# GpSimd waits for its indirect gathers after every five columns of a chunk

### What is the reference?

```python
# L0: graph attention, twice (3 heads, then 1)
e = leaky_relu(alpha_s[src] + alpha_d[dst], 0.2)
p = exp(e - segment_max(e, dst)[dst])
out = segment_sum(h[src] * (p / segment_sum(p, dst)[dst])[:, :, None], dst)
# L1: graph convolution, twice
out = segment_sum(h[src] * (dinv[src] * dinv[dst])[:, None], dst) + b
# L2: sheaf layer
xs, xd = x[src], x[dst]         # householder maps F_s, F_d of an MLP of both
out = x - zeros.at[src].add(msg_s) - zeros.at[dst].add(msg_d)
# L3: tensor product
m = silu(einsum('ei,ej,ijh->eh', x[dst], edge_attr, W)) @ W_lin
agg = segment_sum(m, src)
# each layer: x = layernorm(x + layer(x))
```

### What does the change do?

In all five gather stages GpSimd now waits, before each fifth column of a chunk but the first, until all the gathers issued so far in this chunk have landed. A gather adds 16 to `got[b]` when it lands; `GRP` is 5. The other indirect DMAs of the kernel are as before.

```diff
-def gather_column_loop(g, k, i, j, b, table, G, stage, staged, freed, credit, got, index, count=CH):
+def gather_column_loop(g, k, i, j, b, table, G, stage, staged, freed, credit, got, index, count=CH, pace=False):
 
     g.wait_ge(freed[b], (j + 1) * credit)
     g.tensor_copy(stage[b][:, 0:count], index[:, bass.ds(i * CH, count)]).then_inc(staged[b], 1)
     g.wait_ge(staged[b], j + 1)
     g.nop(nofuse=True)
     for t in range(count):
+        if pace and t % GRP == 0 and t:
+            g.wait_ge(got[b], j * (16 * count) + 16 * t)
+            g.nop(nofuse=True)
         g.indirect_dma_start(out=G[b][:, t, :], out_offset=None, in_=table,
                              in_offset=bass.IndirectOffsetOnAxis(ap=stage[b][:, t:t + 1], axis=0)
                              ).then_inc(got[b], 16)
...
# g1g, g2g
-                    g, k, i, j, b, table, G, stage, staged, stored, 32, got, k.src_i))
+                    g, k, i, j, b, table, G, stage, staged, stored, 32, got, k.src_i, pace=True))
# c1c, c2c
-                    g, k, i, j, b, table, G, stage, staged, stored, 16, got, k.src_i, PCH))
+                    g, k, i, j, b, table, G, stage, staged, stored, 16, got, k.src_i, PCH, True))
# se
-                    gather_column_loop(g, k, i, j, b, table, G, stage, staged, free, 1, got, k.src_i)
+                    gather_column_loop(g, k, i, j, b, table, G, stage, staged, free, 1, got, k.src_i, pace=True)
```

### What did one profiled run look like?

The page is one execution under the profiler, slowest core; times in us unless marked ns, Lnnn a source line. Parts: engine busy times, 40 slices in busy tenths (PEclk is TensorE's granted clock), DMA queues, the critical chain, the costliest instruction groups (busy, mean ns, idle before and its releaser), DMA issues. The chain is left out here.

```text
span 32197.7 us, 276513 instructions
## 1 busy us (share of the span) xinstructions
PE 13115.9 (41%) x71326; PEld 10005.3 (31%) x71326; DVE 15294.0 (48%) x32367; ACT 5709.1 (18%) x8901; POOL 21907.9 (68%) x20450
## 2 busy tenths in 40 slices
PE   2111100211111077775777253535344440766663
PEld 1111100111110066664666232323232230544442
DVE  3444438344442666774666343434444442444442
ACT  0000000000000045553555110101011110333330
POOL 5777750377776177775777677777777774777772
PEclk5555555555555588886888666667666665777775
DMA  3111113111111311111111100010000002000001
GB/s 55 16 16 14 16 10 136 28 27 27 27 27 19 138 36 36 35 33 24 36 36 36 19 14 12 11 14 11 14 12 14 12 11 60 18 15 15 15 11 57
DMA packets 1089090, 933.86 MB, mean 29 GB/s; under 512 B 580668, under 2 KB 1031892, under 8 KB 1063892
## 3 DMA queue, kind: packets, MB, share of 16 engines
q1 hardware_dynamic: 440100, 695.25, 7.4%
q0 software_dynamic: 646368, 201.76, 7.2%
q10 hardware_dynamic: 1872, 28.29, 0.2%
HBM read 497.08 MB, written 426.83 MB: 29 GB/s over the span
## 5 line engine op out<-in xcount | busy, mean ns | idle before, releaser
L494 POOL DMA_INDIRECT se_G<-tab,se_stage x3125 | 3322.5, 1063 | 1038.6 <-issue 1018.6
L494 POOL DMA_INDIRECT g1g_G<-tab,g1g_stage x3125 | 3143.4, 1006 | 1038.0 <-issue 1018.9
L1111 POOL DMA_INDIRECT messages<-pe_M,pe_rstage x2625 | 3207.8, 1222 | 859.8 <-issue 791.2
L494 POOL DMA_INDIRECT g2g_G<-tab,g2g_stage x3125 | 2949.0, 944 | 1038.2 <-issue 1019.2
L1111 POOL DMA_INDIRECT messages<-se_M,se_rstage x2625 | 2979.1, 1135 | 869.9 <-issue 792.5
L494 POOL DMA_INDIRECT c1c_G<-tab,c1c_stage x2125 | 2494.8, 1174 | 659.0 <-issue 640.1
L494 POOL DMA_INDIRECT c2c_G<-tab16b,c2c_stage x2125 | 2479.8, 1167 | 658.9 <-issue 640.0
L1526 PE MATMUL se_pTV<-ident,se_pair 128*32 128x128 f32 x3125 | 532.6, 310 | 4216.0 <-DVE se_pair L1433 4214.5
L712 PE MATMUL g1gh_acc<-g1gh_oh_hi,g1gh_oh_lo 128*128 128x100 bf16 x6250 | 634.3, 284 | 3485.9 <-DVE g1gh_oh_hi L693 3485.9
L1023 PE MATMUL g2gh_pB<-ident_b,src_lo 128*128 128x128 bf16 x2625 | 665.2, 286 | 3254.7 <-DVE rank L1016 3208.3
L1243 PE MATMUL c2cm_acc<-c2cm_hot,c2cm_part 128*128 128x512 f32 x6500 | 1606.3, 405 | 613.5 <-DVE c2cm_hot L1220 607.1
(11 more groups left out here) (600 smaller groups left out, 36638.3 us busy)
## 6 DMA issues: line engine op xcount, KB each, us to landing
scans<-g1w_W SPq DMA_DIRECT2D x25, 3187.5 KB, 10.0
c1cm_row<-match SPq DMA_DIRECT2D x500, 128.0 KB, 3.1
c2cm_row<-match SPq DMA_DIRECT2D x500, 128.0 KB, 3.1
edges<-g2g_G SPq DMA_DIRECT2D x25, 2062.5 KB
g2w_G<-edges SPq DMA_DIRECT2D x25, 2062.5 KB, 11.6
scans<-g2w_W SPq DMA_DIRECT2D x25, 2062.5 KB, 7.3
g1g_G<-tab,g1g_stage POOLq DMA_INDIRECT x3125
g2g_G<-tab,g2g_stage POOLq DMA_INDIRECT x3125
```

What stands on the lines that cost most here:

```text
L494: g.indirect_dma_start(out=G[b][:, t, :], out_offset=None, in_=table, in_offset=bass.IndirectOffsetOnAxis(ap=stage[b][:, t:t + 1], axis=0) ...
L1111: g.indirect_dma_start(out=view, in_=M[b][:, DC + t, :], in_offset=None, out_offset=bass.IndirectOffsetOnAxis(ap=stage[b][:, t:t + 1], axis=0)
```

### How fast was the old version?

| | before |
|---|---|
| time, median of 3 runs | 32238.56 us (32233.15 to 32241.86) |
| profiled execution, its own time | 32199.52 us |
| span of the profiled execution | 32197.7 us |
| GpSimd (POOL) busy | 21907.9 us, 68% |
| VectorE (DVE) busy | 15294.0 us, 48% |
| TensorE (PE) busy | 13115.9 us, 41% |
| DMA packets, bytes | 1089090, 933.86 MB |

### What was expected?

The prediction took GpSimd to set the pace of all five changed stages. 2600 waits at about 1.9 us add 4940 us, less 150 us for fewer long gathers, giving 37030 us, range 36000 to 37700 us.

### Faster or slower?

The kernel now needs 14.9% more time.

The changed kernel takes 37035.04 us (median of 8 runs, 36990.7 to 37048.14) against 32237.6 us before (8 runs, the three of the table above among them): a ratio of 1.1487, with a 95% interval of 1.1475 to 1.15. It is slower by 4797 us. The profiled execution has a span of 37020.9 us, 4823.2 us more than before.

What follows compares the result with a forecast made beforehand.

Steps and rivals of the forecast that it cites:

- That the cost passes to the end whole: All five gather stages: GpSimd sets the pace, so whatever it adds comes out at the end nearly whole.
- The price of a wait, 1.9 us: Gather behind each of 2600 waits: 1.45 us flight plus 0.8 us start, less 0.33 us gap; 4940 us in all.
- The 150 us taken off: Long gathers, as in the matching stages: a waiting GpSimd meets fewer stretches with VectorE in the way; 150 us less.
- The sum: Whole kernel: 4940 us added by 2600 waits, less 150 us for fewer long gathers, giving 37030 us.
- The rival: Long gathers come from a crowded queue, pacing cures all (about 1500 us), waits hide: 30700 us; chance of faster 0.02.

### Why was the prediction right, and which of its terms were off?

**The main cause.** The kernel became slower by 4797 us (ratio 1.1487) because GpSimd sets the pace of all five gather stages (attention `g1g` and `g2g`, convolution `c1c` and `c2c`, sheaf `se`), and each of 2600 new waits leaves it idle for the rest of the flight of the last gather to land, and then until the next one starts: 2.20 to 2.42 us by stage, where the ordinary gap between gathers is 0.30 us. Idle time before the gathers rose by 1156 + 1185 + 1141 + 846 + 818 = 5147 us, which is 1.98 us a wait. Three runs show that it is the flight: with a wait at the same places for all but the gather issued last, the slowdown was 3.8% in place of 14.9%; with a wait that its gather had met long before, there was none (0.9941, against 0.9943 for the same kernel with no waits); and with a wait every 25 columns, 450 in all, it was 802 us, 1.78 us each.

**That the cost passes to the end whole.** The prediction read this from GpSimd's busy and idle time, which filled the stages, and from VectorE's wait for the gathers. It held: the five stages grew by 4780 of the 4823 us of the span, and VectorE waited 653 us longer in the stage where it had waited least.

**The price of a wait, 1.9 us.** It was put together from the flight that is left (2.4 us from issue to landing less the gather's own 0.95 us), the 0.8 us in which a gather starts behind the copy it waits for, and the ordinary gap of 0.33 us that falls away. Measured it is 1.98 us, and each part is near its forecast. The idle time at a wait is 2.28 us at the mean where 2.25 was forecast: the restart takes 0.74 us, an ordinary flight leaves 1.45 us, and some flights are longer, in the matching stages above all (2.42 us of idle time a wait in `c1c`) and at the first wait of a chunk of `g2g` (3.83 us). The gap that falls away is 0.30 us; the 0.33 us were a mean that also held one gap of 3.3 us a chunk, which stays. The rest is the rounding of 1.92 to 1.9. The Trainium skill (DMA: Bandwidth & Descriptors, Anatomy of one DMA) gives a fixed cost of about 2.0 us for a DMA issued from GpSimd and puts most of it down to the confirmation that the data has landed. The trace agrees in size: 2.4 us from issue to landing at the median, 2.1 us at the least. Without the waits the next gather starts 1.25 us after the last, so a flight is hidden behind the gathers that follow; with them a part of one lies open at every fifth.

**The 150 us taken off, because a waiting GpSimd meets less of VectorE's work.** This is the mis-sized term, and it had no working of its own: the gathers became shorter by 191 us in `c1c`, 137 in `c2c` and 16 in `se`, and longer by 9 in the two attention stages, 335 us in all. The direction was right, and the reason has support. With VectorE making 4 in place of 8 of the comparisons of a match and ScalarE the rest, the kernel without waits had a mean gather of 1050 in place of 1174 ns in `c1c`. The mean also falls as GpSimd idles more: 1165 ns with met waits, 1145 with 450 waits, 1108 with waits for four of each five, 1084 with the full waits. And in the traces the gathers of `c1c` that no instruction of VectorE overlaps go from 571 of 2125 before to 815 after, in `c2c` from 641 to 896. No run changed this overlap alone. The Trainium skill (SBUF — State Buffer, SBUF: two separate sides) describes a pair of ports that an instruction of VectorE in certain modes and one of GpSimd lock against each other for a whole instruction, and says that GpSimd cannot write the descriptors of its DMAs meanwhile. The trace agrees in that single gathers take 2.51 us where 0.94 is the rule, beside VectorE's comparisons; which of those hold the lock no run here shows.

**The sum.** 5147 - 335 us, and 32 us less idle time before the scatters of `se` (869.9 to 838.3 us), make 4780 us, where 4940 - 150 = 4790 was forecast. The predicted 37030 us lies 5 us from the measured time, and that closeness is luck: the waits were priced 207 us too low (4%) and the relief 185 us too low (less than half of what it was), and the two errors cancelled.

**The rival, that the long gathers come from a crowded queue which pacing cures (30700 us).** It fell. In `g1g` the mean gather stayed at 1006 ns and in `se` it went from 1063 to 1058 ns, the median landing stayed at 2.4 us, and where gathers became shorter they did so with VectorE's work.

### What carries over to other kernels?

When one engine issues short transfers one behind the other and sets the pace, a wait for the newest of them costs its remaining flight and the restart, times the number of waits; here 1.98 us beyond the ordinary gap, against 1.25 us from one gather to the next. If a stream must be held back, wait for transfers issued several places earlier, with a semaphore that only those signal: with a wait that had been met by the time it was reached, 2600 waits cost nothing that could be measured. Before a wait is added to such an engine, look who is idle for whom: where the consumer already waits for it, the cost passes through whole.

### What did the runs show of the hardware?

In the kernel before, the gathers of the stages of 125 columns have one gap of 3.3 us in each chunk, before the 114th gather (GpSimd's timeline):

```profile
8062.18 0.94 POOL L494 DMA_INDIRECT g2g_G<-tab,g2g_stage  x1 [0.30 <-issue]
8066.42 0.94 POOL L494 DMA_INDIRECT g2g_G<-tab,g2g_stage  x1 [3.30 <-issue]
```

It is at the same place with 2600 waits (3.23 us) and with 450, and is missing in the stages of 85 gathers and in the scatters of 105 a chunk. When the gathers signal two semaphores (the first of each five the one, the other four the other), it shrinks to 0.7 us, the stages lose 64 us of idle time each, and the kernel takes 0.9943 of the time. So its length hangs on how the gathers' signals are shared out, or on something that goes with it. Its place does not: the small gap too stands before the 114th gather, both when 25 and when 100 of the 125 gathers signal the semaphore that GpSimd waits for. A count of the signals on one semaphore alone would not explain that, and what the mechanism is stays open.
